# Four engines' sequences written anew in a two-layer gated attention and MoE kernel, without TensorE's idle products behind the opening

### Which function is being tuned?

```python
x = x + tanh(g_xattn[0]) * attention0(layernorm(x), ctx)   # 16 heads of 8, rotary embedding, softmax
x = x + tanh(g_ffn[0]) * ffn0(layernorm(x))
#   ffn0: sigmoid(x @ W_enc) @ W_s2c -> router softmax, top 2 of 8 -> 8 experts 64 -> 128 relu -> 64,
#         weighted sum -> sigmoid(. @ W_c2s) @ W_dec -> layernorm
x = x + tanh(g_xattn[1]) * attention1(layernorm(x), ctx)   # one head of 128
x = x + tanh(g_ffn[1]) * ffn1(layernorm(x))
#   ffn1: router, top 4 of 8 -> 8 SwiGLU experts 128 -> 341 -> 128, weighted, and a shared expert
```

### What does the change do?

The loops over units, experts and chunks are replaced by flat sequences on TensorE, VectorE, ScalarE and GpSimd. Helpers that did several steps are cut into single steps, which are called one by one. Waits are added to some steps so that buffers stay free of races in the new order. The arithmetic is the same, and the order of the loads too. All 18 idle products behind the opening are left out; the 12 at the opening remain. The diff below is cut to the sequences that matter most.

```diff
 # TensorE
-                for u in range(UNITS):
-                    scores(u)
...
-                front_turn(0)
-                keep_warm(bank_s[1], 2)
-                weigh(UNITS - 3)
-                keep_warm(bank_s[1], 1)
-                front_encode(0)
-                weigh(UNITS - 2)
-                keys()
-                weigh(UNITS - 1)
-                out_turn(B - 2)
-                front_input(0)
-                out_project(B - 2)
-                keep_warm(bank_t[0], 1)
-                front_logits(0)
-                values()
-                output_row()
-                out_turn(B - 1)
-                keep_warm(bank_t[0], 2)
-                out_project(B - 1)
-                fold_weight()
-                front_gates(0)
-                hidden(0)
-                hidden(1)
...
-                front_turn(1)
-                tail_decode_rows(0)
-                fold_keys()
-                tail_spikes(0)
-                front_encode(1)
-                tail_decode(0)
-                fold_bias()
-                front_input(1)
-                front_logits(1)
-                keep_warm(bank_y, 6)
-                hidden(E0)
-                hidden(E0 + 1)
-                keep_warm(bank_y, 3)
-                a_turn(0)
-                keep_warm(bank_y, 1)
-                a_scores(0)
-                keep_warm(bank_y, 1)
-                front_gates(1)
-                keep_warm(bank_y, 1)
...
+                front_turn(0)
+                turn(14)
+                front_encode(0)
+                weigh(11)
+                turn(15)
+                weigh(12)
+                weigh(13)
+                front_input(0)
+                weigh(14)
+                keys()
+                front_logits(0)
+                weigh(15)
+                out_turn(2)
+                values()
+                output_row()
+                hidden(0)
+                hidden(1)
+                out_project(2)
+                front_gates(0)
+                hidden(2)
+                hidden(3)
+                spread_gate0(0)
...
+                front_turn(1)
+                tail_decode_rows(0)
+                tail_spikes(0)
+                front_encode(1)
+                tail_decode(0, 0)
+                tail_decode(0, 1)
+                front_input(1)
+                fold_keys()
+                fold_bias()
+                front_logits(1)
+                hidden(8)
+                hidden(9)
+                a_turn(0)
+                a_scores(0)
+                hidden(10)
+                hidden(11)
+                front_gates(1)
...
 # VectorE
-                front_rows(0)
-                second_part(UNITS - 3)
-                second_part(UNITS - 2)
-                output_sum(B - 2)
-                second_part(UNITS - 1)
-                output_inverse(B - 2)
-                output_divide(B - 2)
-                piece_low_by_vector(0)
-                piece_low_by_vector(1)
-                residual0(B - 2)
-                output_sum(B - 1)
-                output_inverse(B - 1)
-                front_logits(0)
-                output_divide(B - 1)
-                router0.vector_gates(nc, dve, 0)
-                front_input_low(0)
+                maximum(14)
+                shift(14)
+                front_row(0, 0)
+                front_row(0, 1)
+                maximum(15)
+                piece_low_by_vector(0)
+                shift(15)
+                second_part(13)
+                piece_low_by_vector(1)
+                shared_gate(17, 0.0)
+                second_part(14)
+                output_sum(2)
+                second_part(15)
+                output_inverse(2)
+                output_divide(2)
+                front_input_low(0)
+                first_logits(0)
...
 # ScalarE: ahead of the first exponential
+                half_weights()
+                query_bias()
+                piece_high_(0)
+                half_biases()
+                for n in range(0, 3):
+                    exp_full(n)
+                    exp_high(n)
+                gates_tanh()
...
 # GpSimd
-                f_norm.pool_inverse(nc, pool, 0, exponent)
-                pool.wait_ge(pv_done.sem, UNITS)
-                nc.gpsimd.memset(sel1[:, :], 0.0).then_inc(sel1_zeroed.sem, 1)
-                pool.wait_ge(c_ready.sem, 1)
-                pool.wait_ge(piece_low.sem, 2)
-                piece_low_(2)
-                piece_low_(small)
+                f_inverse(0)
+                second_part(12)
+                output_bias(1)
+                clear_selectors()
+                for n in range(2, 5):
+                    piece_low_(n)
...
```

More of the change, by code:

```diff
@@ L132, in pool_inverse, with vector_row @@
             .then_inc(self.steps.sem, 1)
[L134 to L138, removed]
+    def vector_row(self, nc, g, t, out):
+        nc.vector.tensor_scalar(out[:, t, :], self.tile(g, t), self.mean(g, t), self.inverse(g, t),
+                                ALU.subtract, ALU.mult).then_inc(self.rows.sem, 1)
     def tensor_turn(self, nc, pe, g, bank, rows, ident):
@@ L712, in _ @@
+                f_inverse(1)
+                piece_low_(5)
                 ffn_bias(0)
                 ffn_bias(1)
[L714 to L718, removed]
-                attention_bias(0)
-                pool.wait_ge(tot_steps.sem, tot_steps.upto(0))
@@ L731, in _ @@
[L731 to L737, removed]
+                piece_low_(6)
+                d_inverse(0)
+                a_inverse(0)
+                attention_bias(0)
+                piece_low_(7)
+                b_inverse(0)
@@ new lines, in _ @@
+                piece_low_(8)
+                d_inverse(1)
+                a_inverse(1)
+                load_selectors()
+                piece_low_(9)
+                attention_bias(1)
+                piece_low_(10)
+                for n in range(0, 3):
+                    w3_low_(n)
+                b_inverse(1)
+                for n in range(3, 10):
+                    w3_low_(n)
+                for n in range(24, 30):
+                    product_low(n)
+                w3_low_(10)
@@ L738, in _ @@
+                for n in range(30, 33):
+                    product_low(n)
+                w3_low_(11)
+                for n in range(33, 46):
                     product_low(n)
@@ new lines, in _ @@
+                output_gate()
+                exp_full(8)
+                exp_high(8)
+                turned(0)
+                piece_high_(1)
+                for n in range(9, 11):
+                    exp_full(n)
+                    exp_high(n)
+                turned(1)
+                exp_full(11)
+                exp_high(11)
+                piece_high_(2)
+                input_bias()
+                for n in range(12, 14):
+                    exp_full(n)
+                    exp_high(n)
@@ new lines, in _ @@
+                for n in range(10, 13):
+                    relu(n)
+                silu_table()
+                relu(13)
+                relu(14)
+                b_full(0)
+                b_high(0)
+                relu(15)
+                silu(0)
+                second_exp(0)
+                tail_high(1)
+                silu(1)
+                tail_tanh(1, 0)
+                tail_tanh(1, 1)
+                piece_high_(9)
+                silu(2)
+                silu(3)
+                scale_gates(0)
@@ new lines, in _ @@
+                for n in range(4, 7):
+                    silu(n)
+                piece_high_(10)
+                a_turned_rows(1)
+                for n in range(7, 10):
+                    silu(n)
+                a_tanh(0)
+                a_tanh(1)
+                a_halve()
+                silu(10)
+                silu(11)
+                w3_high_(0)
+                w3_high_(1)
+                b_keep(0)
+                a_square()
+                a_fourth()
+                silu(12)
@@ new lines, in _ @@
+                a_turned(1)
+                for n in range(2, 7):
+                    w3_high_(n)
+                    silu(n + 11)
+                b_full(1)
+                b_high(1)
+                for n in range(7, 11):
+                    w3_high_(n)
+                    silu(n + 11)
+                silu(22)
+                second_exp(1)
+                for n in range(23, 26):
+                    silu(n)
+                product_high(24)
+                silu(26)
+                product_high(25)
@@ L1023, in _ @@
+                scale_gates(1)
+                silu(27)
+                product_high(26)
+                b_keep(1)
+                silu(28)
+                product_high(27)
+                silu(29)
+                w3_high_(11)
+                for n in range(28, 46):
+                    product_high(n)
+                    silu(n + 2)
                 act.wait_ge(x_out.sem, x_out.upto(1))
@@ new lines, in a_stat, with a_moment, a_add @@
+                def a_stat(g, t):
```

(366 more changed lines are left out.)

773 lines of the change are left out of this document (354 added, 419 removed).

### What did one profiled run look like?

One profiled execution on the slowest core, in us unless ns is written; L12 is line 12 of the kernel. 1 busy time (PEld: TensorE's weight loads), 2 busy tenths in 40 slices (PEclk: granted clock), 3 DMA queues, 4 the chain that ended last, 5 costly groups with the idle time before them and its releaser, 6 DMA issues.

```text
span 132.4 us, 3248 instructions; the slowest of 8 cores (131.4 to 132.4 us)
## 1 busy us (share of the span) xinstructions
PE 120.8 (91%) x1044; PEld 97.8 (74%) x1044; DVE 102.6 (77%) x350; ACT 83.9 (63%) x210; POOL 72.7 (55%) x93
## 2 busy tenths in 40 slices
PE   6577999999999799978899999989999999999992
PEld 2254777787778476835668799979889999989981
DVE  1569999999899955288787799679998968787572
ACT  3035599999765887775665646666654386767740
POOL 8504887989525479942451064423792266566740
PEclk9999999999999999999999999999999999999999
DMA  3658899200006176800000000000000010000001
GB/s 118 157 99 229 283 299 312 95 0 2 5 0 177 60 240 129 261 7 0 5 0 0 0 0 0 5 5 0 0 5 0 0 45 0 2 0 5 0 2 40
DMA packets 5074, 8.57 MB, mean 65 GB/s; under 512 B 671, under 2 KB 2848, under 8 KB 5058
## 3 DMA queue, kind: packets, MB, share of 16 engines
q1 hardware_dynamic: 4834, 8.16, 21.5%
q0 software_dynamic: 80, 0.14, 0.8%
q10 hardware_dynamic: 144, 0.07, 0.2%
HBM read 8.25 MB, written 0.26 MB: 64 GB/s over the span
## 4 chain that ended last, share of the span: by engine, by line
PE 61%; DVE 16%; issue 8%; ACT 6%; DMA 4%; POOL 2%; SPq 1%; DVEq 0%; POOLq 0%
PE bank L1789 12%; PE bank L309 7%; PE bank L311 7%; PE bank L310 7%; PE bank L1614 5%; DMA a_wa<-in_wa 4%; DVE a_mx L1045 3%; PE bank L1459 2%; DVE a_qz L1274 2%; PE bank L1470 2%; DVE a_ss L1051 2%; PE bank L1445 1%; PE bank L1640 1%; PE bank L1760 1%; PE bank L1597 1%
## 5 line engine op out<-in xcount | busy, mean ns | idle before, releaser
L879 ACT ACTIVATE si<-bank 128x256 f32<-128x256 f32 x48 | 18.4, 384 | 15.8 <-PE bank L311 14.7
L1225 DVE TENSOR_TENSOR gated<-bank,si 128x256 f32<-128x256 f32 x48 | 20.1, 418 | 6.9 <-ACT si L879 6.3
L645 POOL TENSOR_TENSOR agl<-gated,agh 128x256 f16<-128x256 f32 x22 | 14.8, 671 | 12.3 <-ACT agh L889 12.1
L630 POOL TENSOR_TENSOR a_p<-a_p 77x512 f16<-77x512 f32 x13 | 14.8, 1153 | 2.3 <-ACT a_p L749 2.0
L1789 PE MATMUL bank<-l_w,gated 128*128 128x128 f32 x104 | 15.8, 276 | 0.1
L1789 PEld LDWEIGHTS bank<-l_w,gated 128*128 128x128 f32 x104 | 13.6, 191 | 0.6 <-DVE x L1251 0.3
L309 PE MATMUL bank<-xh,w2l 128*128 128x256 f16 x48 | 13.1, 273 | 0.0
L310 PE MATMUL bank<-xl,w2h 128*128 128x256 f16 x48 | 13.1, 273 | 0.0
L309 PE MATMUL bank<-xh,w1l 128*128 128x256 f16 x48 | 13.1, 273 | 0.0
L311 PE MATMUL bank<-xh,w1h 128*128 128x256 f16 x48 | 13.1, 273 | 0.0
L311 PE MATMUL bank<-xh,w2h 128*128 128x256 f16 x48 | 13.1, 272 | 0.0
(11 more groups left out here) (240 smaller groups left out, 342.8 us busy)
## 6 DMA issues: line engine op xcount, KB each, us to landing
ring<-in_w SPq DMA_DIRECT2D x8, 384.0 KB, 9.2
l_w<-in_w SPq DMA_DIRECT2D x4, 384.0 KB, 7.7
wf<-in_wf SPq DMA_DIRECT2D x1, 526.5 KB, 4.8
ring<-in_ws SPq DMA_DIRECT2D x2, 256.0 KB, 6.6
we<-in_ws SPq DMA_DIRECT2D x1, 512.0 KB, 8.3
a_wa<-in_wa SPq DMA_DIRECT2D x3, 128.0 KB, 4.5
wl<-in_wl SPq DMA_DIRECT2D x1, 265.0 KB, 5.1
x<-in_x SPq DMA_DIRECT2D x1, 256.0 KB, 3.0
```

Of the source, the lines that this page charges most:

```text
L630: nc.gpsimd.tensor_tensor(p2[:, u % 4, :], p32[:, u % 2, :], p1[:, u % 4, :], ALU.subtract)\
L645: nc.gpsimd.tensor_tensor(agl[:, n % HALVES, :], ag[:, n % SLOTS, :], agh[:, n % HALVES, :], ALU.subtract).then_inc(ag_low.sem, 1)
L879: nc.scalar.activation(si[:, n % 2, :], bank_h1[n % 2][:, 0:GT], ACT.Silu).then_inc(si_ready.sem, 1)
L1225: nc.vector.tensor_tensor(out, bank_h2[n % 2][:, 0:GT], si[:, n % 2, :], ALU.mult)\
```

### How fast was the old version?

| | before |
|---|---|
| time, median of 3 runs | 134.26 us (133.96 to 134.51) |
| time of the profiled execution | 134.24 us |
| its span, slowest core | 132.4 us (all cores 131.4 to 132.4) |
| granted TensorE clock | 0.999 to 1.000 on every core |
| TensorE busy | 120.8 us, 91% |
| VectorE busy | 102.6 us, 77% |
| ScalarE busy | 83.9 us, 63% |
| GpSimd busy | 72.7 us, 55% |
| chain of waits: TensorE, VectorE, issue, ScalarE, DMA, GpSimd | 61%, 16%, 8%, 6%, 4%, 2% |

### What happened to the run time?

Run time went up by 0.61%.

| | before | after |
|---|---|---|
| time, median of 20 runs | 134.22 us | 135.22 us |
| ratio after to before | | 1.0061, 95% interval 1.0039 to 1.0084 |
| time of the profiled execution | 134.24 us | 134.85 us |
| its spans, eight cores | 131.4 to 132.4 us | 129.8 to 133.0 us |
| granted TensorE clock, eight cores | 0.999 to 1.000 | 0.974 to 1.000 |

The account below looks back on a forecast made before the run. The prediction took TensorE to bound the kernel from about 70 us on, with gains possible before: 134.3 - 1.5 - 1.0 - 0.5 + 0.7 = 132.0 us, between 129.8 and 135.2 us.

Parts of the forecast that it names:

- idle products taken for a cost: Nine idle products in the chain of waits take 1.96 us, mostly covering VectorE's router steps; leaving them out saves 0.5 us.
- The rival: At 58 to 64 us the clock halves without idle products; with a late first weight load, 136 us; slower: chance 0.18.
- a late load charged with 0.7 us: ScalarE's four preparations before its first exponential, one behind a possibly late load, mostly hide in 0.98 us idle; cost 0.7 us.
- The sum of the order: Ahead of about 70 us, savings of 1.5, 1.0 and 0.5 us less a 0.7 us charge: 134.3 to 132.0 us.
- the first router: First MoE's router: low half of the first layer's input made ahead of it; 1.5 us saved of a 3.26 us wait.
- the later folds: Two folds, one in the chain with 0.52 us, now follow the second pair's encoding; estimated to save 1.0 us.
- the chunks could gain little: From about 70 us TensorE is full, 15.00 of 15.00 us at 110 to 125 us, so a new order gains little.

### Why was the prediction wrong?

**What sets the measured outcome: the granted clock, in idle stretches that the change opened.** Forecast were 132.0 us; measured were 135.22 against 134.22 us before. TensorE did little in three stretches, behind a late load at 16 to 18 us, ahead of the first normalised row at 34 to 36 us and in the hand-over to the second pair at 60 to 66 us, and behind them its granted clock fell to 0.50 on seven of eight cores of the profiled execution. With 14 idle products put back in the last two of these stretches and the conversion of the first weight piece moved behind six pairs of exponentials, which closes the first, the same new order took 131.36 us (ratio 0.9791, 0.9767 to 0.9815) with the clock at 1.00 on all cores. Neither was enough alone: with the products alone the median was 135.09 us (ratio 1.0018, 0.9986 to 1.0049), with the conversion alone moved three of four runs took 134.1 us and one 131.86. The kernel before, stripped of its 18 idle products alone, took 136.12 us (1.0108, 1.0051 to 1.0165), and all eight cores fell to the lower level between 58 and 70 us.

**The step that failed: idle products taken for a cost.** The prediction counted 0.5 us of gain for leaving the idle products out of the chain of waits, and had the fall of the clock only as a rival: behind the hand-over, with some 3 us of work at the lower level, a late first weight load and 136 us. The rival's mechanism was the right one and its chance too low; of the three stretches it named the hand-over, and not the one ahead of the first normalised row, which the missing products alone did not open (the kernel before without them fell nowhere but between 58 and 70 us). It named the late load too, but as a delay and not as a stretch behind which the clock falls. That the kernel before had 1.00 granted in every stretch looked at was no evidence of safety: it had 1.00 with the products in place, and lost it on every core without them. As the slowest of eight cores sets the time, falls that only some cores have cost the whole kernel: in all 20 runs of the kernel after the slowest core was at 0.974 or less. In the 17 runs that the ratio counts, the cores that kept the clock have a mean span of 129.6 us, the slowest ones one of 133.2 us (worked out from the list of spans), 3.6 us more. A part of this may be the load, which came at different times on different cores; but with the conversion moved, so that nothing waits for the load ahead of the exponentials, spans at 1.000 have a mean of 128.7 and spans at 0.961 one of 132.3 us, 3.6 us apart as well.

**The second step: a late load charged with 0.7 us.** ScalarE's four preparations ahead of its first exponential were to hide mostly in 0.98 us of its idle time. One of them, the conversion, waited 3.48 us for its load on core 7, and the first exponential came 3.1 us later in the mean of the eight cores (17.1 instead of 14.0 us). Part of it was made up in the attention; with the idle products in place in both cases, moving the conversion back brought the cores at full clock from a mean span of 130.1 us (seven cores) to one of 129.0 us (eight), 1.2 us before rounding. So the term was 1.2 and not 0.7 us. Besides, the late load opened the idle stretch at 16 to 18 us, behind which two of eight cores fell.

**The sum of the order was right in size by luck, and wrong in place.** A saving of 2.3 us net was forecast for the new order without a fall of the clock (1.5 us in the first router, 1.0 by the later folds, 0.5 by the idle products left out, less 0.7 for ScalarE's preparations); on core 5, at full clock in both, the span went from 132.0 to 129.8 us, 2.2 us less. But it was forecast ahead of 70 us, and next to nothing behind, where the second MoE's chunks run. The instructions of the second MoE's first product group show where it came, in the view of one line's instructions (durations in ns, first and last start), core 5 of before and of after:

```profile
L309 PE MATMUL bank<-xh,w1l x48: 269/273/274, 70.2 to 126.3; 128*128 128x256 f16 x48
```

```profile
L304 PE MATMUL bank<-xh,w1l x48: 270/272/283, 70.1 to 124.9; 128*128 128x256 f16 x48
```

The first chunk starts at 70.1 instead of 70.2 us: of the 2.2 us only 0.1 were gained ahead of it. The chunks take 54.8 instead of 56.1 us, and from the last one's start to the end it is 4.9 instead of 5.7 us. That the chunks could gain little was concluded from 110 to 125 us alone, where TensorE was busy for 15.00 of 15.00 us; at 76 to 110 us it was not full. Core 5 in both, before and after (stretch, busy time of TensorE, weight loads, VectorE, ScalarE, GpSimd, then the clock):

```profile
76.00:90.00 14.00, 13.61 (x124) 12.58 (x123) 11.74 (x45) 8.58 (x26) 7.24 (x8) 1.00 0.01 2
90.00:110.00 20.00, 19.85 (x190) 18.03 (x188) 17.59 (x64) 11.67 (x36) 10.19 (x16) 1.00 0.03 8
```

```profile
76.00:90.00 14.00, 14.00 (x130) 13.19 (x128) 12.99 (x51) 8.95 (x28) 7.80 (x9) 1.00 0.07 10
90.00:110.00 20.00, 20.00 (x200) 18.59 (x199) 16.12 (x61) 12.15 (x38) 10.41 (x16) 1.00 0.03 8
```

That closes 0.54 us of idle time in these two stretches. The chunks' gain of 1.3 us is there on every core, whether its clock fell or not (54.8 to 54.9 us after, 56.1 us before); where the rest of it comes from was not isolated.

**The terms for the router (1.5 us), the folds (1.0 us) and the idle products (0.5 us).** The forecast was that the router gains as GpSimd no longer waits 3.26 us for the low half of the first layer's input. That step was right: with the conversion moved and the 14 products put back, GpSimd made the low half of the weight piece at 42.5 instead of 44.3 us (means of eight cores), but the bias products of TensorE, which need the gates too, started at 44.5 instead of 45.3 us, so 0.8 us of the 1.5 came. The first chunk started at 69.1 instead of 70.1 us there (69.05 and 70.12 before rounding), so 1.1 us of the forecast 3.0 us reached it, and 0.3 us of the 1.5 us that were counted for the folds and the idle products. No run has the folds alone, so their 1.0 us stays unmeasured; the idle products were no gain at all, as said above. A cost that the prediction did not have may be a part of what is missing: the new order puts GpSimd at work beside VectorE's normalised rows, and the two of the first pair took 1.86 us (core 7) instead of 0.60, those of the second 1.91 us (core 5) instead of 0.59. The kernel before kept GpSimd idle there. What this costs at the end is not isolated. To take it away by two waits on GpSimd was no remedy: it moved the meeting to the router's last steps, and the kernel with only this edit took 137.61 us.

### What carries over to other kernels?

An idle product in the chain of waits is not a cost until the trace of the kernel without it shows the clock held: take the products out alone first, look at every core's granted clock, and judge by the slowest. When an order is written anew, look for each place where TensorE does little, since in all 20 runs of the kernel after the clock fell on some of the eight cores, and either close it or fill it. One place left open can lose the gain of the others: with the late load as it was, the 14 products brought almost nothing (135.09 us), and with the conversion moved as well the kernel took 131.36 us. Keep conversions that need a load behind the first instruction that the critical path needs, and look at what GpSimd runs beside VectorE's short steps on the path.

### What did the runs show of the hardware?

- The clock fell behind stretches whose single waits were short: on core 7 of the kernel after the longest waits of TensorE at 34 to 36 us and at 60 to 66 us were 1.35 and 0.95 us. It was at 1.00 again from 42 and from 70 us there. On core 1 of the kernel before without idle products it lay under 1.00 in each 2 us from 58 to 70 us.
- VectorE and GpSimd exclude each other for whole instructions in some pairs. A row instruction (128x128 f32, 0.34 us) took up to 1.66 us beside a GpSimd subtraction; a router step of 16 elements took 0.17 us alone and 1.56 us beside a GpSimd subtraction of 1.63 us. Beside GpSimd's clearing of the selector table (2.66 us) the same router steps kept their 0.17 us. The Trainium skill, "SBUF — State Buffer", section "Who interferes with whom", says that a VectorE instruction with two inputs in SBUF contends with a GpSimd instruction that reads SBUF and not with one that only writes it. The traces agree: the router step has two inputs in SBUF, and was held by the subtraction and not by the clearing. The same section says of VectorE's two-port modes, which `tensor_scalar` can enter, that the engine which issues first keeps the shared ports for the whole instruction and that the other "**fully blocks** (not throttle)". The row instruction is such a `tensor_scalar`, and 1.66 us beside a subtraction of 1.64 us agrees; which mode it ran in no trace shows.
- With all eight cores of the kernel after at dense products between 110 and 125 us (15.00 of 15.00 us busy on each), the granted clock was 1.00 in the profiled execution.
